# A transformer block on one core: ranking of the routed rows moved ahead of the last attention work, sends without pacing, and four shared tiles moved behind the routed ones

## What was changed

- `count(0)` stands on PE in step 18 ahead of the last mix, and uses PSUM bank 3 in place of bank 6. `mark(0)`, `rank(0)` and `share_out(0)` stand on DVE right behind `choose(0)`, ahead of `keep_y` of the last batch; `weigh(0)` stands at the head of ACT's step 18.
- POOL's sends have no pace any more.
- The order of the tiles is now: 12 shared (batches 0 to 11), 38 routed, 4 shared (batches 12 to 15). `AHEAD = 12` takes the place of `NB` in all counts; `batch_of` gives the batch of a shared tile. Eight of the first shared tiles, which were a loop of two rounds, are written out.
- All 8 loads of results are issued by SP, group by group, and the second half goes to the tile `bias` in place of `xnT`, which the last four tiles still read.

```diff
+    AHEAD = 12
+    LAPS = (ROUTED - RING) // RING
-    LAPS = (TILES - NB - RING) // RING
...
+        shared_rows = bias[:, :, :].rearrange("p a b -> p (a b)")[:, 0:NB * D].rearrange("p (b d) -> p b d", d=D)
-        result_in = (xn, xnT[:, :].rearrange("p (b d) -> p b d", b=NB))
+        result_in = (xn, shared_rows)
...
+        def count_bank(k):
+            return (3, 6)[k]
...
+            def kind_of(n):
+                return None if not 0 <= n < TILES else "routed" if AHEAD <= n < AHEAD + ROUTED else "shared"
             for u in range(2 * RING):
                 single(u)
                 between(u)
-            with eng.Fori(0, NB // RING - 2) as i:
-                for m in range(RING):
-                    step(RING * i + (2 * RING + m), m, i + 2, lambda k: "shared")
-            for u in range(NB, NB + RING):
+            for u in range(2 * RING, AHEAD + RING):
                 single(u)
             with eng.Fori(0, LAPS) as i:
                 for m in range(RING):
-                    step(RING * i + (NB + RING + m), m, i + (NB // RING + 1), lambda k: "routed")
-            for u in range(NB + RING + LAPS * RING, TILES + 3):
+                    step(RING * i + (AHEAD + RING + m), m, i + (AHEAD // RING + 1), lambda k: "routed")
+            for u in range(AHEAD + RING + LAPS * RING, TILES + 3):
                 single(u)
+        def batch_of(n):
+            return n if isinstance(n, int) and n < AHEAD else n - ROUTED
...
-        def load_results(eng, k):
+        def load_results(eng):
             for m in range(RING):
                 eng.wait_ge(result_sent[m], 16 * (ROUTED // RING + (m < ROUTED % RING)))
             for g in range(NB // 4):
-                eng.dma_start(result_in[k][:, 4 * g:4 * g + 4, :],
+                for k in range(TOP):
+                    eng.dma_start(result_in[k][:, 4 * g:4 * g + 4, :],
...
                     for b in batches:
-                        need(pool, down_kept, min((TOP * batches.start + n * len(batches) + b - batches.start - 8) // 2, NB - 3))
                         nc.gpsimd.indirect_dma_start(
...
             def send_result(r, m):
-                pool.wait_ge(down_kept, r + (NB + 1))
+                pool.wait_ge(down_kept, r + (AHEAD + 1))
...
# ACT, step(t): ahead of keep_q(0)
+                if t == NB + 2:
+                    weigh(0)
...
# DVE, step(t)
                 if t == NB + 2:
                     choose(0)
+                    mark(0)
+                    rank(0)
+                    share_out(0)
                 keep_y()
...
-            mark(0)
-            rank(0)
-            share_out(0)
             own(nc.vector.memset(h_sb[:, :, I:ICH * IC], 0.0))
...
# PE, count(k) and step(t)
+                if k == 0:
+                    pe.wait_ge(yT_kept, y_bank.index(count_bank(0)) + 1)
...
+                if t == NB + 2:
+                    count(0)
                 queries(0)
                 turn_p(0)
                 mix(3, 3)
...
             pe.wait_ge(oT_kept, 2 * NB)
-            count(0)
```

More of the change, by code:

```diff
@@ L296, in run_tiles @@
         def run_tiles(eng, step, between):
+            def kind_of(n):
+                return None if not 0 <= n < TILES else "routed" if AHEAD <= n < AHEAD + ROUTED else "shared"
             def single(u):
-                step(u, u % RING, u // RING, lambda k: None if not 0 <= u - k < TILES else
-                     "shared" if u - k < NB else "routed")
+                step(u, u % RING, u // RING, lambda k: kind_of(u - k))
             for u in range(2 * RING):
@@ L397, in _ @@
                 load_rows(found[r % RING], r % RING)
-            load_results(sp, 0)
+            load_results(sp)
             for g in range(NB // 4):
@@ L647, in keep_yT, with weigh @@
                 nc.scalar.activation(YT[:, g * 512:(g + 1) * 512], bank[y_bank[g]][:, :], ACT.Copy).then_inc(yT_kept, 1)
+            def weigh(k):
+                b = slice(PARTS[k].start, PARTS[k].stop)
+                act.wait_ge(gap_made, k + 1)
+                nc.scalar.activation(share[:, 1, b], share[:, 3, b], ACT.Exp).then_inc(gap_exped, 1)
             def step(t, p, on):
@@ L741, in _ @@
             run_steps(act, step)
[L743 to L746, removed]
             act.wait_ge(biasm_first, 2 * NB)
@@ L765, in step @@
                     if kind(0) == "shared":
-                        src = YT[:, bass.ds(u * P, P)]
+                        src = YT[:, bass.ds(batch_of(u) * P, P)]
                     else:
-                        act.wait_ge(tile_turned, u - (NB - 1))
+                        act.wait_ge(tile_turned, u - (AHEAD - 1))
                         src = bank[6][:, 0:P]
@@ L787, in _ @@
             run_tiles(act, step, between)
-            load_results(act, 1)
         @block.vector
@@ L963, in rank @@
                 own(nc.vector.tensor_copy(up[:, 0, pad + 1:pad + n, :], tot[:, 1:n, :]))
-                own(nc.vector.tensor_tensor(place[:, b, :], bank[6][:, 2 * k * P:2 * k * P + n * NE].rearrange("p (b e) -> p b e", b=n),
+                own(nc.vector.tensor_tensor(place[:, b, :], bank[count_bank(k)][:, 2 * k * P:2 * k * P + n * NE].rearrange("p (b e) -> p b e", b=n),
                                             totals[:, b, :], ALU.subtract))
@@ L1111, in step @@
                     if kind(0) == "routed":
-                        r = u - NB
-                        dve.wait_ge(rows_loaded[m], 16 * (lap - NB // RING + 1))
+                        r = u - AHEAD
+                        dve.wait_ge(rows_loaded[m], 16 * (lap - AHEAD // RING + 1))
                         src = bank[6][:, 0:P]
                     else:
-                        src = YT[:, bass.ds(u * P, P)]
+                        src = YT[:, bass.ds(batch_of(u) * P, P)]
                     dve.wait_ge(yh_made, u + 1)
@@ L1144, in step @@
                         lap_n = lap - (1 if m < 3 else 0)
-                        need(dve, result_sent[q], 16 * (lap_n - NB // RING))
+                        need(dve, result_sent[q], 16 * (lap_n - AHEAD // RING))
                         nc.vector.tensor_copy(result[:, q, :], bank[7][:, 0:D])
-                        nc.vector.tensor_copy(dest_ring[:, q:q + 1], dest_of[:, bass.ds(n - NB, 1)]).then_inc(down_kept, 1)
+                        nc.vector.tensor_copy(dest_ring[:, q:q + 1], dest_of[:, bass.ds(n - AHEAD, 1)]).then_inc(down_kept, 1)
             def between(u):
@@ L1286, in count @@
                 load_flat = load[:, b, :].rearrange("p b e -> p (b e)")
-                mm(bank[6][:, 2 * k * P:2 * k * P + n * NE], before[:, :], load_flat, True, True)
-                mm(bank[6][:, (2 * k + 1) * P:(2 * k + 1) * P + n * NE], ones[:, :], load_flat, True, True).then_inc(ranks_made, 1)
+                if k == 0:
+                    pe.wait_ge(yT_kept, y_bank.index(count_bank(0)) + 1)
+                mm(bank[count_bank(k)][:, 2 * k * P:2 * k * P + n * NE], before[:, :], load_flat, True, True)
+                mm(bank[count_bank(k)][:, (2 * k + 1) * P:(2 * k + 1) * P + n * NE], ones[:, :], load_flat, True, True).then_inc(ranks_made, 1)
             def step(t, p, on):
@@ L1442, in step @@
             def step(u, m, lap, kind):
-                if isinstance(u, int) and u == NB:
+                if isinstance(u, int) and u == AHEAD:
                     pe.wait_ge(table_made, 1)
@@ L1472, in step @@
                     last.then_inc(down_made, 1)
-                if m == RING - 2 and kind(0) != "shared":
-                    load_experts(u - (NB + RING - 2))
+                if m == RING - 2 and kind(1) == "routed":
+                    load_experts(u - (AHEAD + RING - 2))
                 if kind(2):
```

16 lines of the change are left out of this document (7 added, 9 removed).

## The program it belongs to

```python
shared_out = _expert(x, sg, su, sd)                 # one expert for every row
logits = x @ wr.T + rb
probs = jax.nn.softmax(logits, axis=-1)
scores, idx = jax.lax.top_k(probs, TOP_K)           # 2 of 7 experts for each row
scores = scores / scores.sum(axis=-1, keepdims=True)
...
for e in range(E_ROUTED):
    out = out + w[..., e:e + 1] * _expert(x, rg[e], ru[e], rd[e])
# _expert(h, g, u, d): (silu(h @ g.T) * (h @ u.T)) @ d.T, inner width 352
```

## Where the time went without the edit

| | us |
|---|---|
| median of 3 runs | 437.17 |
| the three runs | 437.86, 432.62, 437.17 |
| the profiled execution's own time | 437.97 |
| its span, first to last instruction | 436.2 |
| attention and all before it | 0 to about 277 |
| shared tiles 0 to 15 | 282.2 to 321.4 |
| PE waits for the first routed rows | 321.4 to 328.35 |
| routed tiles | 328.35 to 419.8 |
| results back, additions, stores | 419.8 to 436.2 |

### Profiler output for the unedited kernel

One profiled execution on the slowest core, in us unless ns is written; L12 is line 12 of the kernel. 1 busy time (PEld: TensorE's weight loads), 2 busy tenths in 40 slices (PEclk: granted clock), 3 DMA queues, 4 the chain that ended last, 5 costly groups with the idle time before them and its releaser, 6 DMA issues. The chain is left out here.

```text
span 436.2 us, 10247 instructions
## 1 busy us (share of the span) xinstructions
PE 359.3 (82%) x2921; PEld 297.6 (68%) x2922; DVE 291.2 (67%) x1144; ACT 279.5 (64%) x935; POOL 228.7 (52%) x253
## 2 busy tenths in 40 slices
PE   0286776999999999999997989587948999999930
PEld 0275655677777777777775647487948999899920
DVE  2838385888888898888889893568524555555514
ACT  1374684999999999999996783345523444444410
POOL 5024833688766667667772542076750444444430
PEclk9997995999999999999999687859997999999995
DMA  6726199970000000000000000011111222121118
GB/s 187 198 78 198 52 221 207 207 141 2 2 2 2 3 2 2 3 0 2 2 2 2 1 2 0 2 50 51 55 43 45 57 61 61 49 60 58 39 19 271
DMA packets 39479, 26.54 MB, mean 61 GB/s; under 512 B 4465, under 2 KB 37131, under 8 KB 39439
## 3 DMA queue, kind: packets, MB, share of 16 engines
q1 hardware_dynamic: 33680, 19.55, 20.1%
q0 software_dynamic: 2240, 4.23, 2.9%
q10 hardware_dynamic: 3518, 2.26, 1.8%
HBM read 12.89 MB, written 13.54 MB: 61 GB/s over the span
## 5 line engine op out<-in xcount | busy, mean ns | idle before, releaser
L675 ACT ACTIVATE p_space<-p_space,low 128x129 f32<-128x129 f32 x256 | 99.0, 392 | 6.3 <-DVE low L1011 6.3
L494 POOL TENSOR_TENSOR p_space<-p_space,inv 128x516 f32<-128x516 f32 x64 | 67.0, 1049 | 66.1 <-DVE inv L1019 66.1
L1007 DVE SCALAR_TENSOR_TENSOR p_space<-bank,rn,biasm_space 128x129 f32<-128x129 f32 x256 | 72.1, 344 | 22.2 <-PE bank L1181 21.9
L485 POOL TENSOR_TENSOR biasm_space<-bias,madd 128x516 f32<-128x516 f32 x64 | 75.6, 1193 | 7.4 <-DVE p_space L1007 7.3
L536 POOL DMA_INDIRECT result_rows<-oT_space,dest_ring x38 | 37.3, 982 | 60.3 <-DVE dest_ring L1147 60.3
L760 ACT ACTIVATE biasm_space<-bank 128x384 f32<-128x384 f32 x54 | 26.6, 492 | 58.3 <-PE bank L1178 58.2
L1178 PE MATMUL bank<-ident,p_space 128*128 128x128 f32 (+1 forms) x272 | 48.5, 297 | 2.4 <-POOL p_space L494 2.1
L675 ACT ACTIVATION_READ_ACCUMULATOR p_space<-p_space,low 128x1 f32 x256 | 48.6, 190 | 0.0
L1181 PE MATMUL bank<-DT,biasm_space 128*128 (+1 forms) x324 | 46.5, 281 | 1.3 <-ACT biasm_space L760 1.3
L1181 PE MATMUL bank<-GH,yh 128*128 (+1 forms) x108 | 41.3, 382 | 6.8 <-DVE yl L1118 6.8
L690 ACT ACTIVATE pT<-bank 128x512 f32<-128x512 f32 x64 | 37.3, 583 | 13.7 <-PE bank L1181 12.5
(11 more groups left out here) (217 smaller groups left out, 682.8 us busy)
## 6 DMA issues: line engine op xcount, KB each, us to landing
sent_rows<-fill_row SPq DMA_DIRECT2D x2, 1950.0 KB, 23.0
sent_rows<-fill_row SPq DMA_DIRECT2D x2, 1885.0 KB, 19.1
q_space<-sent_rows SPq DMA_DIRECT2D x38, 65.0 KB
xs<-in_x_dram SPq DMA_DIRECT2D x4, 256.0 KB, 6.4
bias<-bias_rows SPq DMA_DIRECT2D x1, 1024.0 KB, 6.0
xnT<-result_rows ACTq DMA_DIRECT2D x4, 256.0 KB, 6.1
xn<-result_rows SPq DMA_DIRECT2D x4, 256.0 KB, 5.2
out_dram<-xs SPq DMA_DIRECT2D x4, 256.0 KB, 2.4
```

The source lines that it names most:

```text
L485: nc.gpsimd.tensor_tensor(biasm[:, b % 2, heads, :], bias[:, heads, :], madd[:, b:b + 1, :].to_broadcast([P, HC, KEYS]), ALU.add).then_inc ...
L494: nc.gpsimd.tensor_tensor(v, v, spread(inv[:, b % 2, heads], KEYS), ALU.mult).then_inc(p_normed, 1)
L675: last = nc.scalar.activation(v, v, ACT.Exp, bias=low[:, b % 2, h:h + 1], accum_out=den[:, b % 2, h:h + 1])
L1007: last = nc.vector.scalar_tensor_tensor(Pb[:, q, h, :], src, rn[:, q, h:h + 1], biasm[:, q, h, :], ALU.mult, ALU.add)
```

## Measured

Run time went down by 0.64%.

The changed kernel takes 433.66 us (median of 20 executions, 429.91 to 436.38), the kernel before 437.4 (20 executions, 432.62 to 438.29) in the same comparison. The ratio is 0.9936, 95% interval 0.9912 to 0.996: faster by 0.6%, or 2.8 us, with an interval that ends well short of 2%; the medians are 3.7 us apart. 432.0 was forecast. The profiled execution took 434.13 us; 2.1 us of that lie outside its span, where it was 1.8 before.

The account below looks back on a forecast made before the run. The chain of sends was taken to bound the kernel until the first routed rows, then PE, then the results' way back. -3.9 - 1.3 + 7.8 - 7.6 - 0.2 = -5.2 us gave a median of 432.0 us, range 427.5 to 437.0.

Parts of the forecast that it names:

- The bound: Before the routed tiles, the chain from expert choice through counts, ranks and sends ends PE's 6.9 us wait; then PE bounds.
- Counts and ranks, -3.9: Ahead of the last mix, ranks begin at 274.0 in place of 277.86: 3.9 us earlier, bounds 3.4 to 4.1.
- No pace, -1.3: Between first and last send on POOL, the pace cost 1.3 us in sum, which goes.
- rival (c): POOL's sends stretch beside DVE's work, 1.51 us each in place of 1.26: 7.7 us more, 439.7; chance 0.08.
- First row at 323.1: PE turns the first routed rows at 323.1 in place of 328.35, 5.2 us earlier.
- Four tiles behind, +7.8 on PE: Four shared tiles moved behind the routed ones, where PE is the bound, add 7.8 us (4 x 1.96).
- The wait at the end, -7.8 (7.6 and 0.2): DVE's waits for results after the last tile go: 7.6 us, and 0.2 before the third group.
- The slack of 0.4 to 0.7 us: At the end, the first and third result groups arrive just in time for DVE, by 0.4 to 0.7 us.
- The sum: All terms together on the profiled execution: -5.2 us, a span of 431.0 and a time of 432.8.
- (b): Rival: PE's clock stays low after the longer wait for routed rows, or result loads miss cover: 436; chance 0.14.
- (d): Rival: faster by more than 2%, median 427.4 if caught in the condition of the 432.62 us run; chance 0.16.

Follow-up runs that it names:

- counts_back: The changed kernel with counts, marks, ranks and shares of the first part back behind the attention; 438.34 us, ratio 1.0064 to the kernel before.
- no_pace_only: The kernel before without the pace of the sends, and nothing else changed; 434.43 us, ratio 0.9978 to the kernel before.
- eight_ahead: The changed kernel with 8 shared tiles ahead of the routed ones and 8 behind; 440.37 us, ratio 1.0123 to the kernel before.
- counts_only: The kernel before with only the first part's counts, ranks and shares moved ahead of the last mix; 433.41 us, ratio 0.9956 to the kernel before.
- sixteen_one_queue: The changed kernel with all 16 shared tiles ahead, results still loaded by SP alone; 433.46 us, ratio 0.9919 to the kernel before.
- sixteen: The changed kernel with all 16 shared tiles ahead and results loaded by two queues as before; 433.11 us, ratio 0.9933 to the kernel before.

## Looking back

### Why the prediction was right, and where it was off

**The bound.** Right. The chain of the sends ends PE's wait, and what shortens it passes on to the end one for one (counts_back, no_pace_only).

**Counts and ranks, -3.9.** Right in mechanism, and close in size: the pair that was profiled gives 10.85 - 6.95 = 3.9, but that match owes something to a clock that rose sooner; pairs at the same clock give 3.4 to 3.6, the lower part of the stated bounds (3.4 to 4.1). Not seen: that this clock belongs to the execution, not to the program. The working used the 0.55 of that stretch for its own 0.9 us of counting (it was 0.77 in the profile after, and 1.04 in eight_ahead at the clock of before), and did not ask what else in the 3.9 hung on it. In time, counts_only gave 1.9 us (0.3 to 3.5).

**No pace, -1.3.** Right against the kernel before: 1.2 to 1.3, and no wait took its place. (31 intervals of 1.26 us are 39.1, not 39.2, which changes nothing.) With the counts early the pace cost less: 40.18 in counts_only against 39.5 without it, 0.7 us. All 32 sends of the profile after took 0.95 or 0.96 us, but for the first (1.21) and two of 0.99 and 1.00, so rival (c) did not happen. By the rule of the Trainium skill, "SBUF — State Buffer", section "SBUF: two separate sides", sends beside DVE's float32 copies within SBUF would have been held up. The largest such copies beside the sends were 128x4 here (0.17 us); the send beside four scalings of 128x128 within SBUF (1.23 us together) took 0.96 us. So nothing was stretched by the instructions that stand here, and larger copies were not tested.

**First row at 323.1.** It came at 321.97, of which 1.28 is the earlier start: 323.25 on the clock of the profile before.

**Four tiles behind, +7.8 on PE.** Measured +8.25 and +7.8 (row to last down, the two profiles of the change). In the first, the starts of the gates show 0.5 us more at the half clock behind the wait (there for 4.5 us, before for 3.5) and 0.5 in the step of the last routed gate (2.44 in place of 1.96), less 0.6 for a shorter drain, which the forecast took as the same. The second has the last two of these and not the first.

**The wait at the end, -7.8 (7.6 and 0.2).** *This step was mis-sized*: last down to end went from 16.44 to 10.37 and 10.02, so 6.1 to 6.4. The forecast took the loads on SP's queue at 0, with up to 1 us; they cost 0.7 by themselves (sixteen_one_queue), and with them the second group came 1.3 to 1.5 us late, where I had looked at the first and third only. The 282 GB/s that the working took for SP's queue alone were those of two queues, with 80.0% and 18.9% of the engines' time between 4 and 6 us, and loads of ACT among them, so that figure said nothing of one queue. The slack of 0.4 to 0.7 us that I named was not enough for either. The sentence that moving the tiles is worth nothing by itself was too kind: it costs 1.3 to 2 us, the queue's 0.7 included.

**The sum.** -3.90 - 1.23 + 0.03 + 8.25 - 6.07 = -2.9 for the profiled pair, -5.2 forecast: 0.1 of the difference is the pace, 0.45 the tiles on PE, 1.7 the wait at the end. The medians are 3.7 apart, between this pair and the other (4.8), so the forecast for the median was 1.7 us too low. It also took the time outside the span as unchanged; this was 1.8 us in all profiles of kernels with the pace and 2.1 to 2.2 in all without it, and what adds the 0.3 stays open.

**Rivals.** (b) did not happen, and a longer wait is not what keeps the clock low: behind the first routed row the half clock lasted 3.5 us in the profile before (wait 6.9 us), 4.5 and 3.3 in the two of the change (12.9 and 14.1), 6.0 in counts_only (7.1) and 5.0 in eight_ahead (20.5). Filled, the wait is worth 1.7 or 1.8 us, whether it is short or long. (c) did not happen, see above. (d) The kernel before has two kinds of execution: in the comparisons of the experiments 21 of 71 took 431.4 to 433.2 us with a mean granted clock of 0.934 to 0.942, the others 434.9 to 438.3 with 0.923 to 0.927. The 432.62 of the forecast is of the first kind by its time. That this kind has the full clock around 270 is seen in no_pace_only only (mean 0.942); both profiles of the kernel before are of the other kind (0.923).

**Left open.** What decides which clock an execution gets in the attention's last steps; and how much of the 1.4 us between sixteen and the change would show in the time, which would need many more executions; and what the early counts are worth at the full clock.

### What to carry to other kernels

When work is moved from in front of a wait to behind the bound, price both ends separately: in front it was free only because another chain set the end, and behind it costs in full, whatever it covers; here four tiles paid 7.8 us for 6.3, and eight paid 16.2 for 8.0 (both with one queue for the results). The two small edits on the chain that really ended the wait (an earlier rank and no pace) were the whole gain. Before a difference of 1% is read from one pair of profiles, cut both at a point which the change does not touch, and look at the granted clock on either side of it: a term can match its forecast because the clock changed, as the 3.9 here did in part.

### What the runs showed of the hardware

- One program had the half clock (0.50) or the full clock (1.00) in the same stretch from execution to execution, with its share of the time: 0.95 us from the choice to the first send in the change (6.95 and 6.00). With late counts it was 2.5 us between two kernels that differ in the pace only (10.85 and 8.34).
- How long the half clock lasted behind a wait (3.3 to 6.0 us) did not follow the length of the wait (5.0 to 20.5 us).
- The clock across a wait of 6.4 or 14.1 us was held by matmuls that nobody reads: 34 of 0.17 us kept 1.00 to the first row and saved 1.7 us, 76 saved 1.8 us.
- Indirect DMAs of 128 rows issued by POOL followed each other by 1.26 us, 32 in a row (the first by 1.51), beside DVE's scalings of 128x128 and its products of up to 128x352.
- Eight loads of 256 KB through one queue ended 0.7 us later than through two, in the one profile that compares them, and in no time that could be told apart.
